# An attention and FFN block on eight cores: inputs by partition, and the first stage ordered around them

## The chip, the cores and the metric

The kernel runs on the 8 NeuronCores of one Trainium2 chip, all with the same program and no exchange between them. The metric is the device time in microseconds of the slowest core. Two groups of four cores (0 to 3, 4 to 7) are the two dies.

## What is computed

`x` is (4, 512, 128) float32. The layer norm of x goes through an attention block (16 heads of 64, with norms of its own ahead of q, k and v, a mask that adds -999 to one entry, a small MLP), the result is normed and added to x, and the same is done with a gated FFN whose weights are -1, 0 and 1:

```python
def _forward(x, ...):
    q = (_ln(x, lnq_s, lnq_b) @ Wq + bq)      # k and v alike, 16 heads of 64
    scores = jnp.einsum('bhqd,bhkd->bhqk', q, k) / SMAX
    p = jax.nn.softmax(scores + mask, axis=-1)
    att = jnp.einsum('bhqk,bhkd->bhqd', p, v)
    h = att @ Wo + bo + x
    m = jax.nn.gelu(_ln(h, lnm_s, lnm_b) @ W1 + b1) @ W2 + b2
    return m + h
x = x + _layernorm(_L0_attn_ref(_layernorm(x), ...))
x = x + _layernorm(_L0_ffn_ref(_layernorm(x), ...))
```

## The kernel before

Each core has 256 query tokens (two tiles of 128) and the 512 tokens of their batch as keys (four tiles). The 16 heads are taken in 8 pairs. The program is written by hand for each engine, with a semaphore for each product; an instruction waits only for what its `wait_ge` names, and each engine works strictly in the order of its own text. Float32 products are made exact by splitting values into a high and a low part.

**Transfers.** SP's queue issues `x`, `wk`, `wq`, `wv`, eleven pieces of `wf`, `wo`, `w1m`, `w2m` (L214 to L222). ScalarE's queue issues `ident`, `vec` (all per-partition vectors, one column each, L576) and `rows` (three rows of 128 for all partitions, L577).

**First stage.** TensorE multiplies the identity with itself 34 times (`START_PRODUCTS`, L395) while it waits for `z`. VectorE takes the absolute values of the value norm's scale and bias into `zb` (L761 to L763), then the statistics of `x` (L768, L771), and asks GpSimd for the root (L708). It makes `z`, the normed x (L777), and `xb`, the residual with the bias `bo` (L781, L784). TensorE transposes z into two banks (L408); VectorE makes `zk` from one (L788), ScalarE `zq` and `zv` from the other (L588, L590). Then come keys and queries of pair 0 (L238, L252; high parts `kh`, `qh` by ScalarE, L597, L601; low parts `kl`, `ql` by VectorE, L796, L801). The values are scaled by a bound: VectorE reduces `wv` to `w_top` (L791), multiplies it with `zb` (L792), TensorE sums over partitions (L414), and VectorE makes `v_scales` (L848, L849). The values are eight tiles of 128 x 512: a product on TensorE into one of four banks (L270), its high part by ScalarE (L624), its low part by VectorE (L834). All eight are done before the loop, with the scores of pair 0, keys and queries of pair 1 between them. GpSimd makes the constants (L699 to L704), the root, and the low parts of weights and z (L714), which wait for `xb`.

**The loop.** Step i makes on TensorE the keys of pair i + 2 (L231, a split product), the scores for the maxima of pair i + 1 (L289), the shifted scores of pair i (L319), queries of i + 2, the maxima's transposition (L301), the product of probabilities and values of pair i - 1 (L341 to L343). VectorE takes the maxima (L806) in two halves, low parts, `low_max` (L841, a look at a piece of `wf`), the shift (L813). ScalarE takes exponents (L609) and their high parts (L617), GpSimd the low parts of the probabilities (`plo`, L721). `done(ins)` makes VectorE wait for its own instruction.

The lines of the step's order on VectorE:

```python
if is_pair(i + 1):
    maxima(i + 1, 1)
if is_pair(i):
    low_halves(i)
if is_pair(i + 2):
    queries_lo(i + 2)
if is_pair(i + 1):
    shift_rows(i + 1)
```

Of the kernel before, what the change touches and what calls it, by code (L numbers as in the profile page):

```python
# [41 lines left out]
START_PRODUCTS, FILL_PRODUCTS, NORM_PRODUCTS, TWO_NORMS_PRODUCTS = 34, 6, 13, 18  # L42
# [40 lines left out]
PV_END = 2 * QT * V1  # L83
BOUND = SC + 1
# [5 lines left out]
def build(nc, a, out):  # L90
    with ExitStack() as stack:
# [9 lines left out]
        ident = tensor("ident", [P, P])  # L101
        ident_r = tensor("ident_r", [P, P], F32R)
        vec = tensor("vec", [P, VCOLS])
# [29 lines left out]
        ones = tensor("ones", [P, P])  # L133
# [31 lines left out]
        names = ("x_in vec_in ident_in rows_in wk_in wq_in wv_in wo_in mlp_in ffn_in "  # L165
# [20 lines left out]
        def queries_at(j):  # L186

            return ps[:, PV if j < 2 else KQ, 0:OWN_TOKENS]

# [21 lines left out]
        with nc.Block() as block:  # L211
            @block.sync
            def _(sp):
                sp.dma_start(x[:], a["x"].rearrange("(t p) d -> p t d", p=P)).then_inc(s["x_in"], 16)  # L214
                sp.dma_start(wk[:], a["wk"]).then_inc(s["wk_in"], 16)
                sp.dma_start(wq[:], a["wq"]).then_inc(s["wq_in"], 16)
                sp.dma_start(wv[:], a["wv"]).then_inc(s["wv_in"], 16)
                for g in range(FFN_GROUPS):
                    sp.dma_start(wf[:, g, :], a["wf"][:, g, :]).then_inc(s["ffn_in"], 16)
                sp.dma_start(wo[:], a["wo"]).then_inc(s["wo_in"], 16)  # L220
                sp.dma_start(w1m[:], a["w1m"]).then_inc(s["mlp_in"], 16)
                sp.dma_start(w2m[:], a["w2m"]).then_inc(s["mlp_in"], 16)  # L222
                sp.wait_ge(s["res_made"], 1)
                sp.dma_start(out.rearrange("(t p) d -> p t d", p=P), res[:]).then_inc(s["stored"], 16)
                sp.wait_ge(s["stored"], 16)

            @block.tensor
            def _(pe):
# [34 lines left out]
                def value_tile(n):  # L263

                    if n == 0:
                        pe.wait_ge(s["zv_made"], 1)
                        pe.wait_ge(s["wv_in"], 16)
                    if n >= ST_BANKS:
                        pe.wait_ge(s["v_lo"], n - ST_BANKS + 1)
                    pe.matmul(ps[:, n % ST_BANKS, :], zv[:, tile(n // 2)], wv[:, n % 2 * 512:n % 2 * 512 + 512],  # L270
                              start=True, stop=True).then_inc(s["v_out"], 1)
# [32 lines left out]
                def shifted(j, g):  # L304

                    u = j % SLOTS
                    if g == 0:
                        pe.wait_ge(s["kl_made"], j + 1)
                        pe.wait_ge(s["ql_made"], j + 1)
                        pe.wait_ge(s["shift_made"], j + 1)  # L310
                        if j == 0:
                            pe.wait_ge(s["v_lo"], 2 * KT)
                    if j:
                        pe.wait_ge(s["exp_made"], 2 * (j - 1) + g + 1)
                    for t in range(2):
                        at = tile(2 * g + t)
                        for n, (w, m) in enumerate(((kh[u], qh[u]), (kl[u], qh[u]), (kh[u], ql[u]), (k_row, shift[j % 2]))):
                            for h in A_B:
                                ins = pe.matmul(ps[:, ST + 2 * g + h, t * OWN_TOKENS:(t + 1) * OWN_TOKENS],  # L319
                                                w[HALF[h], at], m[HALF[h], :], start=n == 0, stop=n == 3)  # L320
                    ins.then_inc(s["st_out"], 1)

                def values(j, h):
                    u = j % 2
                    if j == 0 and h == 0:
                        pe.wait_ge(s["ones_set"], 1)
                        pe.wait_ge(s["ql_made"], 2)
# [75 lines left out]
                pe.wait_ge(s["ident_in"], 16)  # L403
# [23 lines left out]
                value_tile(7)  # L427

                for i in STEPS:
# [144 lines left out]
            def _(act):  # L574
                act.dma_start(ident[:], a["ident"]).then_inc(s["ident_in"], 16)
                act.dma_start(vec[:], a["vec"]).then_inc(s["vec_in"], 16)  # L576
                act.dma_start(rows[:], a["rows"].unsqueeze(0).to_broadcast([P, len(ROWS), D])).then_inc(s["rows_in"], 16)  # L577
# [7 lines left out]
                act.wait_ge(s["vec_in"], 16)  # L585
# [34 lines left out]
                def values_hi(n):  # L620
                    if n == 0:
                        act.wait_ge(s["v_scales_set"], 1)
                    act.wait_ge(s["v_out"], n + 1)
                    act.activation(val[:, n // 2, n % 2 * 8:n % 2 * 8 + 8, 0:HD],  # L624
                                   ps[:, n % ST_BANKS, :].rearrange("p (g w) -> p g w", w=HD), ACT.Identity,
                                   scale=v_scales[:, 0:1]).then_inc(s["v_hi"], 1)
# [16 lines left out]
                for n in range(5, 8):  # L643
# [46 lines left out]
            def _(pool):  # L690
# [5 lines left out]
                pool.wait_ge(s["ident_in"], 16)  # L696
                pool.tensor_copy(ident_r[:], ident[:]).then_inc(s["ident_set"], 1)
                pool.wait_ge(s["vec_in"], 16)
# [7 lines left out]
                pool.wait_ge(s["half_set"], 1)  # L706
                pool.wait_ge(s["v_asked"], 2)
                pool.tensor_tensor(ry[:], rv[:], half[:].to_broadcast([P, KT + QT]), ALU.pow).then_inc(s["v_rooted"], 1)  # L708

                pool.wait_ge(s["xb_made"], 1)  # L710
# [38 lines left out]
            def _(dve):  # L749
# [9 lines left out]
                dve.memset(ones[:], 1.0)  # L759
                dve.wait_ge(s["vec_in"], 16)  # L760
                done(dve.scalar_tensor_tensor(zb[:], col("lnv_b"), -1.0, col("lnv_b"), ALU.mult, ALU.max))  # L761
                done(dve.scalar_tensor_tensor(zs[:], col("lnv_s"), -1.0, col("lnv_s"), ALU.mult, ALU.max))
                done(dve.scalar_tensor_tensor(zb[:], zs[:], Z_TOP, zb[:], ALU.mult, ALU.add))  # L763
# [10 lines left out]
                dve.tensor_scalar(rv[:, KT:KT + QT], mv[:, 0:QT, 1], EPS, None, ALU.add).then_inc(s["v_asked"], 1)  # L774
                dve.wait_ge(s["v_rooted"], 1)
# [3 lines left out]
                dve.wait_ge(s["rows_in"], 16)  # L779
                for t in range(QT):  # L780
                    ins = dve.tensor_scalar(xb[:, t, :], x[:, t, :], mv[:, t, 0:1], ry[:, KT + t:KT + t + 1],  # L781
                                            ALU.subtract, ALU.mult)
                done(ins)
                dve.tensor_tensor(xb[:], xb[:], row("bo").unsqueeze(1).to_broadcast([P, QT, D]), ALU.add).then_inc(s["xb_made"], 1)  # L784

# [4 lines left out]
                dve.wait_ge(s["wv_in"], 16)  # L790
                done(dve.tensor_reduce(w_top[:], wv[:], AX, ALU.max, apply_absolute_value=True))  # L791
                dve.tensor_tensor(w_top[:], w_top[:], zb[:], ALU.mult).then_inc(s["bound_parts"], 1)  # L792
# [38 lines left out]
                def values_lo(n):  # L831
                    dve.wait_ge(s["v_hi"], n + 1)
                    at = val[:, n // 2, n % 2 * 8:n % 2 * 8 + 8, :]
                    dve.scalar_tensor_tensor(at[:, :, V_LO:VW], ps[:, n % ST_BANKS, :].rearrange("p (g w) -> p g w", w=HD),  # L834
# [11 lines left out]

                dve.wait_ge(s["bound_out"], 1)
# [17 lines left out]
                for n in range(5, 8):  # L865
                    values_lo(n)

                for i in STEPS:
# [4 lines left out]
                    if is_pair(i + 1):  # L873
                        maxima(i + 1, 1)
                    if is_pair(i):
# [109 lines left out]
def layouts(inputs):  # L985
# [7 lines left out]
    def blocks(w):  # L993
# [6 lines left out]
             "w2m": blocks(attn("W2")), "wf": np.concatenate(groups, axis=1), "ident": np.eye(P, dtype=np.float32),  # L1000
             "rows": np.stack([attn("bo"), attn("b2"), ffn("w3_s")])}
# [23 lines left out]
```

## Time and profile before

| | |
|---|---|
| median of 3 runs | 120.67 us (120.44 to 121.29) |
| profiled execution, its time | 120.89 us |
| its span on the slowest core (3) | 118.7 us |
| spans of the cores | 112.6 to 118.7 us |
| busy on core 3: TensorE, its weight loads, VectorE, ScalarE, GpSimd | 98.1, 76.8, 80.8, 68.7, 50.3 us |
| moved by DMA | 6.10 MB in 3692 packets |

A span runs from a core's first to its last instruction; the time of the execution is 2.2 us longer. The attention loop with the first stage takes up the first 70% of the span, and the tail is a sequence of small dependent pieces. The granted clock is that of TensorE, as a share of 2.4 GHz.

### The profile page before, as it was taken

The numbers are of one execution on the slowest core, as the hardware profiler recorded it, in microseconds if no ns is written. First come the engines' busy times: TensorE is split into PE (matmuls) and PEld (weight loads), VectorE is DVE, ScalarE is ACT, GpSimd is POOL, SyncE is SP. The second block draws the span as 40 slices with busy tenths as digits, with TensorE's granted clock in tenths as the row PEclk, the third lists the DMA queues.
The fourth block names the chain that finished last, engine by engine and source line by source line (L and its number), as shares of the span: only waits on it lengthen the run. The fifth ranks groups of instructions, "written<-read, shape, count | busy, mean of one in ns | idle before, by whom it ended". The sixth has DMA issues, their size and how long they took to land.

```text
span 118.7 us, 2551 instructions; the slowest of 8 cores (112.6 to 118.7 us)
## 1 busy us (share of the span) xinstructions
PE 98.1 (83%) x1027; PEld 76.8 (65%) x1027; DVE 80.8 (68%) x169; ACT 68.7 (58%) x95; POOL 50.3 (42%) x48
## 2 busy tenths in 40 slices
PE   0693389989896999999999989999997996899920
PEld 0692235335485787879696979998945536789810
DVE  0007684698994969888897986578458463867862
ACT  2116046565679796869696969279803952942500
POOL 3006273900009685767758486324031032524520
PEclk9999955899999999999999999999999999999997
DMA  1999998910000000000000000000000000000001
GB/s 47 197 245 253 356 256 229 317 52 0 0 6 0 0 8 0 0 6 3 0 6 0 6 0 0 6 0 0 6 0 0 0 0 0 6 0 0 3 6 44
DMA packets 3692, 6.10 MB, mean 51 GB/s; under 512 B 480, under 2 KB 1760, under 8 KB 3680
## 3 DMA queue, kind: packets, MB, share of 16 engines
q1 hardware_dynamic: 3248, 5.64, 16.9%
q10 hardware_dynamic: 432, 0.29, 1.3%
q8 instruction: 9, 0.15, 0.5%
q14 instruction: 3, 0.02, 0.1%
HBM read 5.80 MB, written 0.13 MB: 50 GB/s over the span
## 4 chain that ended last, share of the span: by engine, by line
PE 49%; DVE 26%; DMA 6%; issue 5%; POOL 5%; ACT 4%; POOLq 1%; ACTq 0%; DVEq 0%
DVE neg L806 8%; DMA vec<-in_vec 6%; PE ps L231 6%; PE ps L319 6%; PE ps L270 6%; PE ps L289 5%; PE ps L382 3%; PE ps L341 3%; PE ps L342 2%; PE ps L343 2%; PE ps L395 2%; PE ps L490 2%; PE ps L496 2%; POOL plo L721 2%; DVE val L834 2%
## 5 line engine op out<-in xcount | busy, mean ns | idle before, releaser
L721 POOL TENSOR_TENSOR plo<-p,phi 128x1024 f16<-128x1024 f32 x14 | 29.9, 2139 | 27.7 <-ACT phi L617 23.4
L806 DVE TENSOR_REDUCE neg<-ps 128x2 fp32r<-128x1024 f32 x16 | 19.6, 1225 | 4.3 <-PE ps L292 3.7
L609 ACT ACTIVATE p<-ps 128x1024 f32<-128x1024 f32 x16 | 16.3, 1021 | 9.2 <-PE ps L319 8.9
L617 ACT ACTIVATE phi<-p 128x1024 f16<-128x1024 f32 x15 | 15.9, 1058 | 1.1
L395 PE MATMUL ps<-ident 128*128 128x128 f32 x58 | 9.1, 319 | 4.0 <-DMA ident<-in_ident 4.0
L341 PE MATMUL ps<-val,phi 128*128 128x65 f16 x112 | 11.7, 193 | 0.0
L342 PE MATMUL ps<-val,phi 128*128 128x64 f16 x112 | 11.7, 194 | 0.0
L343 PE MATMUL ps<-val,plo 128*128 128x65 f16 x112 | 11.6, 192 | 0.0
L395 PEld LDWEIGHTS ps<-ident 128*128 128x128 f32 x58 | 8.3, 169 | 4.0 <-DMA ident<-in_ident 4.0
L341 PEld LDWEIGHTS ps<-val,phi 128*128 128x128 f16 x112 | 10.3, 96 | 0.2
L342 PEld LDWEIGHTS ps<-val,phi 128*128 128x128 f16 x112 | 10.3, 97 | 0.1
L343 PEld LDWEIGHTS ps<-val,plo 128*128 128x128 f16 x112 | 10.3, 99 | 0.0
L319 PE MATMUL ps<-qh,kh 64*128 64x256 f32 x64 | 9.8, 300 | 0.5 <-DVE val L834 0.5
L289 PE MATMUL ps<-kh,qh 64*128 64x512 f32 x32 | 8.0, 494 | 1.7 <-DVE neg L806 1.7
L319 PE MATMUL ps<-ql,kh 64*128 64x256 f32 x64 | 9.2, 279 | 0.0
L270 PE MATMUL ps<-wv,zv 128*128 128x512 f32 x16 | 9.2, 705 | 0.0
L319 PE MATMUL ps<-qh,kl 64*128 64x256 f32 x64 | 9.2, 278 | 0.0
L319 PE MATMUL ps<-shift,k_row 64*128 64x256 f32 x64 | 9.1, 276 | 0.0
L624 ACT ACTIVATE val<-ps,v_scales 128x512 f16<-128x512 f32 x8 | 5.5, 687 | 4.2 <-PE ps L270 4.2
L289 PEld LDWEIGHTS ps<-kh,qh 64*128 64x128 f32 x32 | 3.0, 183 | 7.2 <-DVE neg L806 3.7
L834 DVE SCALAR_TENSOR_TENSOR val<-ps,v_scales,val 128x512 f16<-128x512 f32 x8 | 5.9, 748 | 2.2 <-ACT val L624 1.9
L399 PE MATMUL ps<-phi 128*128 128x512 f16 x31 | 7.2, 380 | 0.1
(170 smaller groups left out, 245.5 us busy)
## 6 DMA issues: line engine op xcount, KB each, us to landing
wf<-in_wf SPq DMA_DIRECT2D x11, 256.0 KB, 11.2
wqk<-in_wk SPq DMA_DIRECT2D x1, 512.0 KB, 7.3
wqk<-in_wq SPq DMA_DIRECT2D x1, 512.0 KB, 9.0
wv<-in_wv SPq DMA_DIRECT2D x1, 512.0 KB, 10.7
wo<-in_wo SPq DMA_DIRECT2D x1, 512.0 KB, 13.8
x<-in_x SPq DMA_DIRECT2D x1, 256.0 KB, 3.7
rows<-in_rows ACTq DMA_DIRECT2D x1, 192.0 KB, 9.7
w1m<-in_w1m SPq DMA_DIRECT2D x1, 128.0 KB, 12.7
```

What stands on the lines that cost most here:

```text
L270: pe.matmul(ps[:, n % ST_BANKS, :], zv[:, tile(n // 2)], wv[:, n % 2 * 512:n % 2 * 512 + 512], start=True, stop=True).then_inc(s["v_out"], 1)
L289: ins = pe.matmul(ps[:, SC + h, :], qh[u][HALF[h], tile(t)], kh[u][HALF[h], :], start=True, stop=t > 0)
L319: ins = pe.matmul(ps[:, ST + 2 * g + h, t * OWN_TOKENS:(t + 1) * OWN_TOKENS], w[HALF[h], at], m[HALF[h], :], start=n == 0, stop=n == 3)
L341: pe.matmul(dst, ph, v[:, 0:V1], start=t == 0, stop=False)
L342: pe.matmul(dst[:, 0:HD], ph, v[:, V_LO:VW], start=False, stop=False)
L343: ins = pe.matmul(dst, pl, v[:, 0:V1], start=False, stop=t == KT - 1)
L395: pe.transpose(ps[:, WARM, 0:P], ident[:], ident[:])
L609: act.activation(p32[g][:].rearrange("p h t n -> p (h t n)"), ps[:, ST + 2 * g:ST + 2 * g + 2, :].rearrange("p b n -> p (b n)"), ACT.Exp, ...
L617: act.activation(phi[j % 2][:, g].rearrange("p h t n -> p (h t n)"), p32[g][:].rearrange("p h t n -> p (h t n)"), ACT.Copy).then_inc(s["ph ...
L721: pool.tensor_tensor(plo[j % 2][:, g], p32[g][:], phi[j % 2][:, g], ALU.subtract).then_inc(s["plo_pool"], 1)
L806: dve.tensor_reduce(neg[j % 2][:, t, :].rearrange("p (h w) -> p h w", h=2)[:, :, 0], ps[:, SC:SC + 2, :], AX, ALU.max, negate=True).then_i ...
L834: dve.scalar_tensor_tensor(at[:, :, V_LO:VW], ps[:, n % ST_BANKS, :].rearrange("p (g w) -> p g w", w=HD), v_scales[:, 0:1], at[:, :, 0:HD] ...
```

## The change

- **Inputs.** The host lays `x` out as 128 rows of 512 numbers, one for each partition (128 packets of 2 KB instead of 512 of 512 B). `ident` and `vec` become one tensor, `given`, 128 x 183, the only transfer in ScalarE's queue. `rows` moves to SP's queue, behind `wv` and ahead of `wf`.
- **First stage.** `zb` comes behind the request for the root. GpSimd takes the root ahead of the constants, and the low parts wait for `zk` instead of `xb`. `xb` moves into step 0 of the loop, behind the second half of the maxima.
- **Value bound.** The product of `w_top` and `zb` on VectorE goes; TensorE multiplies them as it sums, `w_top` as the stationary operand broadcast over 128 columns, behind value tile 0 instead of ahead of it. The reduction of `wv` is followed by `kl` and `ql` of pair 0, and `v_scales` come after these.
- **Last value tile.** Tile 7 is made in step 0: its product in bank `PV` behind the queries of pair 2, the high part behind the exponents, the low part behind the shift. The first product of probabilities and values waits for it.
- `START_PRODUCTS` is 28 instead of 34.

```diff
-START_PRODUCTS, ... = 34, 6, 13, 18
+START_PRODUCTS, ... = 28, 6, 13, 18
+LAST_TILE = 2 * KT - 1
-        ident = tensor("ident", [P, P])
+        given = tensor("given", [P, P + VCOLS])
+        ident, vec = given[:, 0:P], given[:, P:P + VCOLS]
+        def value_bank(n):
+            return n % ST_BANKS if n < LAST_TILE else PV
-                sp.dma_start(x[:], a["x"].rearrange("(t p) d -> p t d", p=P)).then_inc(s["x_in"], 16)
+                sp.dma_start(x[:].rearrange("p t d -> p (t d)"), a["x"]).then_inc(s["x_in"], 16)
                 sp.dma_start(wv[:], a["wv"]).then_inc(s["wv_in"], 16)
+                sp.dma_start(rows[:]..., a["rows"].to_broadcast([P, len(ROWS) * D])).then_inc(s["rows_in"], 16)
@@ TensorE
+                    if n == LAST_TILE:
+                        pe.wait_ge(s["ql_made"], 2)
-                            pe.wait_ge(s["v_lo"], 2 * KT)
+                            pe.wait_ge(s["v_lo"], LAST_TILE)
+                value_tile(0)
                 pe.wait_ge(s["bound_parts"], 1)
-                pe.matmul(ps[:, BOUND, 0:1], ones[:], w_top[:], start=True, stop=True).then_inc(s["bound_out"], 1)
-                value_tile(0)
+                pe.matmul(ps[:, BOUND, 0:1], w_top[:].to_broadcast([P, P]), zb[:], start=True, stop=True).then_inc(s["bound_out"], 1)
-                value_tile(7)
                     if is_pair(i + 2):
                         queries(i + 2)
+                    if i == 0:
+                        value_tile(LAST_TILE)
@@ ScalarE
-                act.dma_start(ident[:], a["ident"]).then_inc(s["ident_in"], 16)
-                act.dma_start(vec[:], a["vec"]).then_inc(s["vec_in"], 16)
-                act.dma_start(rows[:], ...).then_inc(s["rows_in"], 16)
+                act.dma_start(given[:], a["given"]).then_inc(s["given_in"], 16)
                         exp(i, 1)
                         probabilities_hi(i, 1)
+                    if i == 0:
+                        values_hi(LAST_TILE)
@@ GpSimd
+                pool.wait_ge(s["v_asked"], 2)
+                pool.tensor_tensor(ry[:], rv[:], half[:]..., ALU.pow).then_inc(s["v_rooted"], 1)
                 (the constants)
-                pool.wait_ge(s["xb_made"], 1)
+                pool.wait_ge(s["zk_made"], 1)
@@ VectorE
-                (zb, zs, zb: ahead of the statistics)
+                (zb, zs, zb: behind the request for the root)
-                (xb: ahead of zk)
-                done(dve.tensor_reduce(w_top[:], wv[:], AX, ALU.max, apply_absolute_value=True))
-                dve.tensor_tensor(w_top[:], w_top[:], zb[:], ALU.mult).then_inc(s["bound_parts"], 1)
+                dve.tensor_reduce(w_top[:], wv[:], AX, ALU.max, apply_absolute_value=True).then_inc(s["bound_parts"], 1)
+                keys_lo(0)
+                queries_lo(0)
                 dve.wait_ge(s["bound_out"], 1)
                 (v_scales)
-                keys_lo(0)
-                queries_lo(0)
                     if is_pair(i + 1):
                         maxima(i + 1, 1)
+                    if i == 0:
+                        dve.wait_ge(s["rows_in"], 16)
+                        (xb: two halves, done, the sum with bo)
                     if is_pair(i):
                         low_halves(i)
                     ...
                     if is_pair(i + 1):
                         shift_rows(i + 1)
+                    if i == 0:
+                        values_lo(LAST_TILE)
```

## Rows read from the trace of the kernel before

**Rows 1.** Cores: span and mean granted clock.

```profile
core 2: 112.7 us, clock 0.981
core 3: 118.7 us, clock 0.964
```

**Rows 2.** Page, part 4: the chain that ended last, largest shares by line.

```profile
DVE neg L806 8%; DMA vec<-in_vec 6%; PE ps L231 6%; PE ps L319 6%; PE ps L270 6%; PE ps L289 5%; PE ps L382 3%; PE ps L341 3%; PE ps L342 2%; PE ps L343 2%; PE ps L395 2%; PE ps L490 2%; PE ps L496 2%; POOL plo L721 2%; DVE val L834 2%
```

**Rows 3.** DMA issues, core 3: transfer, queue, count, KB, us from issue to landing.

```profile
wv<-in_wv SPq DMA_DIRECT2D x1, 512.0 KB, 10.7
...
x<-in_x SPq DMA_DIRECT2D x1, 256.0 KB, 3.7
...
ident<-in_ident ACTq DMA_DIRECT2D x1, 64.0 KB, 3.2
vec<-in_vec ACTq DMA_DIRECT2D x1, 27.5 KB, 7.6
```

**Rows 4.** DMA issues, core 2.

```profile
vec<-in_vec ACTq DMA_DIRECT2D x1, 27.5 KB, 3.5
```

**Rows 5.** Timeline, core 3, first stage: start, us, engine, line, instruction [idle before, releaser].

```profile
9.65 0.88 DVE L768 BATCH_NORM_STATS2 stat<-x 128x6 f32<-128x128 f32 x4
...
13.76 0.60 DVE L781 TENSOR_SCALAR xb<-x,mv,ry 128x128 f32<-128x128 f32 x2
13.90 1.23 PE L408 MATMUL ps<-ident,z 128*128 128x128 f32 x8 [4.09 <-DVE z L777]
14.40 0.43 DVE L784 TENSOR_TENSOR xb<-xb,rows 128x256 f32<-128x256 f32 x1
...
14.90 2.35 POOL L714 TENSOR_TENSOR wkl<-wqk,wkh 128x1024 fp32r<-128x1024 f32 x1 [2.21 <-DVE xb L784]
...
16.70 0.57 DVE L792 TENSOR_TENSOR w_top<-w_top,zb 128x1 f32<-128x1 f32 x1
```

**Rows 6.** Windows, core 3: busy by engine, then granted clock, DMA share, GB/s.

```profile
16.00:21.00 5.00, 5.00 (x9) 2.60 (x9) 2.60 (x6) 2.64 (x6) 2.56 (x3) 0.50 0.88 216
```

**Rows 7.** Timeline, core 2, first stage and first maxima of step 0.

```profile
4.01 6.53 PE L395 MATMUL ps<-ident 128*128 128x128 f32 x34 [4.01 <-DMA ident<-in_ident]
...
10.38 1.04 PE L408 MATMUL ps<-ident,z 128*128 128x128 f32 x8
...
13.11 0.69 ACT L597 ACTIVATE kh<-ps,vec 128x512 fp32r<-128x512 f32 x1
...
14.34 0.73 DVE L796 SCALAR_TENSOR_TENSOR kl<-ps,vec,kh 128x512 fp32r<-128x512 f32 x1
...
15.09 1.49 ACT L624 ACTIVATE val<-ps,v_scales 128x512 f16<-128x512 f32 x2
...
26.00 1.22 DVE L806 TENSOR_REDUCE neg<-ps 128x2 fp32r<-128x1024 f32 x1
```

**Rows 8.** Timeline, core 3, end of the first stage and step 0.

```profile
27.82 2.74 PE L270 MATMUL ps<-wv,zv 128*128 128x512 f32 x6
...
29.60 2.47 DVE L834 SCALAR_TENSOR_TENSOR val<-ps,v_scales,val 128x512 f16<-128x512 f32 x3
...
31.98 1.22 DVE L806 TENSOR_REDUCE neg<-ps 128x2 fp32r<-128x1024 f32 x1
...
34.93 0.68 DVE L841 TENSOR_REDUCE low_max<-wf 128x1 f32<-128x512 uint16 x1
...
35.65 2.14 POOL L721 TENSOR_TENSOR plo<-p,phi 128x1024 f16<-128x1024 f32 x1 [11.69 <-ACT phi L617]
...
35.97 0.48 DVE L801 SCALAR_TENSOR_TENSOR ql<-ps,vec,qh 128x256 fp32r<-128x256 f32 x1 [0.36 <-ACT qh L601]
...
36.60 0.47 PE L231 MATMUL ps<-zkh,wkh 128*128 128x512 f32 x1 [1.09 <-DVE ql L801]
...
36.89 1.06 ACT L617 ACTIVATE phi<-p 128x1024 f16<-128x1024 f32 x1
...
38.03 1.23 DVE L806 TENSOR_REDUCE neg<-ps 128x2 fp32r<-128x1024 f32 x1 [1.24 <-PE ps L292]
```

More of the change, by code:

```diff
@@ L217, in _ @@
                 sp.dma_start(wv[:], a["wv"]).then_inc(s["wv_in"], 16)
+                sp.dma_start(rows[:].rearrange("p r d -> p (r d)"), a["rows"].to_broadcast([P, len(ROWS) * D])).then_inc(s["rows_in"], 16)
                 for g in range(FFN_GROUPS):
@@ L267, in value_tile @@
                         pe.wait_ge(s["wv_in"], 16)
-                    if n >= ST_BANKS:
+                    if ST_BANKS <= n < LAST_TILE:
                         pe.wait_ge(s["v_lo"], n - ST_BANKS + 1)
-                    pe.matmul(ps[:, n % ST_BANKS, :], zv[:, tile(n // 2)], wv[:, n % 2 * 512:n % 2 * 512 + 512],
+                    pe.matmul(ps[:, value_bank(n), :], zv[:, tile(n // 2)], wv[:, n % 2 * 512:n % 2 * 512 + 512],
                               start=True, stop=True).then_inc(s["v_out"], 1)
@@ L642, in _ @@
                 queries_hi(1)
-                for n in range(5, 8):
+                for n in range(5, LAST_TILE):
                     values_hi(n)
@@ L695, in _ @@
                 pool.memset(mask_row[:, 1:P + 1].bitcast(F32), 0.0)
-                pool.wait_ge(s["ident_in"], 16)
+                pool.wait_ge(s["given_in"], 16)
                 pool.tensor_copy(ident_r[:], ident[:]).then_inc(s["ident_set"], 1)
-                pool.wait_ge(s["vec_in"], 16)
+                pool.wait_ge(s["half_set"], 1)
+                pool.wait_ge(s["v_asked"], 2)
+                pool.tensor_tensor(ry[:], rv[:], half[:].to_broadcast([P, KT + QT]), ALU.pow).then_inc(s["v_rooted"], 1)
+                pool.wait_ge(s["given_in"], 16)
                 pool.tensor_copy(k_row[:, 0:S - 1], col("one_row").to_broadcast([P, S - 1]))
@@ L778, in _ @@
                 ins.then_inc(s["z_made"], 1)
[L779 to L784, printed above, removed]
                 dve.wait_ge(s["z_turned"], 1)
@@ L864, in _ @@
                 queries_lo(1)
-                for n in range(5, 8):
+                for n in range(5, LAST_TILE):
                     values_lo(n)
@@ L874, in _ @@
                         maxima(i + 1, 1)
+                    if i == 0:
+                        dve.wait_ge(s["rows_in"], 16)
+                        for t in range(QT):
+                            ins = dve.tensor_scalar(xb[:, t, :], x[:, t, :], mv[:, t, 0:1], ry[:, KT + t:KT + t + 1],
+                                                    ALU.subtract, ALU.mult)
+                        done(ins)
+                        dve.tensor_tensor(xb[:], xb[:], row("bo").unsqueeze(1).to_broadcast([P, QT, D]), ALU.add).then_inc(s["xb_made"], 1)
                     if is_pair(i):
@@ L999, in layouts @@
     given = {"wq": attn("Wq"), "wk": attn("Wk"), "wv": attn("Wv"), "wo": blocks(attn("Wo")), "w1m": attn("W1"),
-             "w2m": blocks(attn("W2")), "wf": np.concatenate(groups, axis=1), "ident": np.eye(P, dtype=np.float32),
-             "rows": np.stack([attn("bo"), attn("b2"), ffn("w3_s")])}
+             "w2m": blocks(attn("W2")), "wf": np.concatenate(groups, axis=1),
+             "rows": np.concatenate([attn("bo"), attn("b2"), ffn("w3_s")])[None]}
     return {name: np.ascontiguousarray(w) for name, w in given.items()}, np.concatenate(vectors)
@@ L1014 @@
         mine = np.concatenate([x[core // 2, own:], x[core // 2, :own]])
+        by_partition = mine.reshape(KT, P, D).transpose(1, 0, 2).reshape(P, KT * D)
         vec = np.concatenate([vectors, np.stack(constants(core))]).T
-        given = {"x": np.ascontiguousarray(mine), "vec": np.ascontiguousarray(vec), **shared}
+        first = np.concatenate([np.eye(P, dtype=np.float32), vec], axis=1)
+        given = {"x": np.ascontiguousarray(by_partition), "given": np.ascontiguousarray(first), **shared}
         maps.append({f"in_{name}": w for name, w in given.items()})
```

31 lines of the change are left out of this document (12 added, 19 removed).

## The prediction, made before the changed kernel ran

> **What bounds the kernel now.** I read the spans of the cores first. They don't agree: core 2 ends at 112.7 us and the slowest, core 3, at 118.7 [rows 1]. The page has core 3. In the shares of its chain the second entry is not arithmetic: it is the landing of `vec`, 6% of the span [rows 2]. Next I read the DMA issues. On core 3 the small `vec` is issued at 1.2 and lands 7.6 us later, so at 8.8; `x`, nine times as large, lands 3.7 after its issue at 0.7, at 4.4 [rows 3]. On core 2 `vec` lands after 3.5 us, at 4.7 [rows 4]. VectorE waits for `vec` with its first useful instruction and has the statistics of `x` queued behind it, so on core 3 they start at 9.65 although `x` is there at 4.4 [rows 5].
>
> That lateness is paid twice. The transposes of z on TensorE start at 13.90 on core 3 and at 10.38 on core 2: 3.52 us. On core 3 TensorE idles 4.09 us ahead of them [rows 5], and after that its granted clock is 0.50, 1.2 instead of 2.4 GHz [rows 6]; on core 2 it goes from the identity products straight on [rows 7]. The first maxima of step 0 (of pair 1) start 15.62 after the transposes on core 2 (26.00), 18.08 after them on core 3 (31.98) [rows 7, 8]. So the half clock costs 2.46, and both together 5.98 of the 6.0 us between the cores. Behind that point the cores run alike (118.7 - 31.98 = 86.72; 112.7 - 26.00 = 86.70). Core 2 is thus already a measurement of most of this change. I call the start of the transposes T, and work from core 2: the span is T + 102.3.
>
> **Part 1: the inputs.** `ident` and `vec` become one transfer, first in ScalarE's queue, and VectorE no longer needs it before the statistics. `ident` in that place lands 3.2 after its issue [rows 3]. The merged one has 92 KB instead of 64 and shares the engines with `x`, so I bound its landing by `ident` (3.9) and by `x` (4.4) and take 4.4, since the two start together. `x` has 128 packets for 512 and shouldn't be later. Then the statistics start at 4.4, and by core 3's distance (9.65 to 13.90, 4.25) z is there at 8.7. It is no longer z that decides T then, but the identity products: on core 2, 34 of them take 6.53 [rows 7], and its T of 10.38 is their end. Six fewer save at most 6 x 0.19 (the mean of the 34) and at least 6 x 0.13 (eight transposes take 1.04, at the faster pace that the last ones have too); I take 0.7, as it is the last that go. Starting at 4.4 instead of 4.0 gives up to 0.4 back. T = 10.38 - 0.7 + 0.4 = 10.1; the bounds are 9.3 (z just in time, nothing lost) and 10.9.
>
> The transfer of `rows` goes into SP's queue behind `wv` and ahead of the eleven of `wf`, and its first reader moves to step 0. Everything behind it is issued about half a microsecond later; their first reader is `low_max` at 34.93 [rows 8]. Cost nothing. `wk`, `wq` and `wv` lose a competitor, which helps below.
>
> On GpSimd the square root goes ahead of the constants. The six small copies now run beside z, from about 7.5; their first reader, the first scores, comes at some T + 5 = 15. If each were as long as `w_top`'s 0.57 [rows 5] they would end at 11. Nothing. GpSimd's low parts wait for zk instead of `xb`: some 0.5 later, and `zkl` waits for ScalarE anyway.
>
> VectorE's three tiny instructions for `zb` lie in the wait for the root. A row says what they could meet there: the product `w_top` took 0.57 and ended at 17.27 when GpSimd's `wkl` ended at 17.25 [rows 5]. If `zb` has to wait for the root like this, z comes 0.4 later, and if z itself has to wait for the first constant, 0.6 more: 9.7, still ahead of T.
>
> **Part 2: the value bound.** The product with `zb` leaves VectorE (0.57, off the path: the keys' and queries' products follow each other on TensorE meanwhile), and the reading of the bound goes behind `kl` and `ql`. On core 2 `kh` is there at 13.80, and ScalarE starts the first value tile at 15.09, T + 4.71, held up only by its own queue [rows 7]. Now `kl` and `ql` take VectorE from T + 3.42 for 0.7 + 0.5, then two small instructions and their waits, 0.35: `v_scales` stand at T + 5.0. That is 0.3 later than ScalarE could go on, and VectorE's first low part, the maxima behind it and all up to step 0 move with it: **+0.30** (0 to 0.5). It needs `wv` by T + 2.2 = 12.3, as the reduction of `wv` (1.2) now stands ahead of `kl`. On core 3 it landed at 2.25 + 10.7 = 12.95 [rows 3]. With 192 KB of some 2.1 MB ahead of it gone, and 384 packets, I expect about a microsecond less. So it just fits.
>
> **Part 3: the last value tile.** Three low parts took 2.47 ahead of step 0 [rows 8], two take 0.82 less, and TensorE's tile ahead of keys(2) goes as well: **-0.82** (0.6 to 0.86).
>
> **Part 4: what step 0 gets.** VectorE gets `xb`: the two halves and the sum took 13.76 to 14.83, some 1.0 [rows 5]. It goes where `low_max` stood, at 34.93, and `low_max` (0.68) then ends at 36.6; `ql` for pair 2, which had waited to 35.97, starts 0.62 later, and keys(3) on TensorE, 36.60 before, waits for it. TensorE's own value tile (three took 2.74, so 0.9) hides in the 1.09 that it idled there. Then VectorE has the last low part queued ahead of the next maxima. It waits for ScalarE, where the high part stands behind the exponent's copy that ends at 37.95, so 38.6; the low part runs 38.6 to 39.3, while the scores for the maxima are there at 38.65. The maxima start at 39.3 instead of 38.03 [rows 8]: **+1.27** (1.0 to 1.4). TensorE's next scores wait for these maxima, and nothing later gives that back: the maxima and TensorE alternate from pair to pair, and core 3 carried its whole delay of 6 us to the end [rows 1].
>
> **Sum.** Core 2's 112.7 - 0.3 (T 10.1 for 10.38) + 0.30 - 0.82 + 1.27 = 113.2 us. All cores should be like this, with the late ones of the products the slowest. The profiled execution took 120.89 us for its span of 118.7, 2.2 more; so 115.4, and against the median of the runs (120.67, 0.2 lower) **115.2 us**. Of the 5.5 us, 6.0 are the late `vec` with its low clock and 0.3 the earlier T; parts 2 to 4 together cost 0.75.
>
> **The rivals.** *A. `xb` meets GpSimd.* The sum in `xb` reads two tiles of SBUF, like `w_top`. In step 0 it would start 0.64 after the first half (13.76 to 14.40), at 35.57, and GpSimd's `plo` of 2.14 starts at 35.65 [rows 5, 8]. If `plo` comes first, it ends at 37.7, the sum at 38.1 and `low_max` at 38.8; keys(3) start 0.63 behind `ql`, at 39.4, and the maxima 1.43 after them at 40.8: 1.5 more than above, 116.7 us. VectorE is 0.08 ahead by these rows, thin. I give it 0.25. The Trainium skill (SBUF — State Buffer, section "SBUF: two separate sides") says so outright: the pair of ports that VectorE and GpSimd share is locked for a whole instruction by whichever comes first. By that rule, with `plo` first, the time is 116.7, and with the sum first `plo` starts 0.4 late and costs nothing; the trace agrees with the lock, by the 0.57 of `w_top`.
>
> *B. `wv` becomes the bound.* If the reduction waits for it, as it would at core 3's 12.95 [rows 3], all behind is 0.7 late: 115.9. For it: it is one of the last to land of what the first stage needs. Against it: less is ahead of it. 0.12.
>
> *C. T is earlier.* If the products are as quick as the transposes and `x` a little earlier, T is 9.3 to 9.6: 114.6. 0.13.
>
> *D. The other side: the merged transfer lands where `vec` did.* It has nothing ahead of it in its queue, as `ident` had nothing, but if it lands at 8.8, TensorE's first product does too, T is 8.8 + 5.4 = 14.2, and with core 3's half clock (+2.46) the span is 102.3 + 14.2 + 0.75 + 2.46 = 119.7, and the time 121.9; slower than now from a landing at about 7.8, without the low clock not before 10. 0.03.
>
> *E. Nothing comes of it:* z is late on some core for another reason, TensorE idles, and the half clock stays, giving 113.2 + 2.46 to 118.7: 118 to 120.5 us. 0.05, as the 4.09 of idle time goes.
>
> **The numbers.** The forecast has 0.42, A 0.25, C 0.13, B 0.12, E 0.05, D 0.03. The range from 114.0 (C with `xb` cheaper than its row) to 117.2 (A with T at 10.6) leaves out D and E and the rims. Changes under 1% can't be told from none here. Faster by over 1%: all but D and the upper half of E, 0.95; within 1% 0.03, slower 0.02.
>
> **What would show it.** The statistics start at about 4.4 on every core, the spans of the cores lie within 2 us of each other, and the clock shows no 0.50 before 100 us. Transposes at 9.3 to 10.5, directly behind the products. First value tile on ScalarE 5.0 after them. The maxima of pair 2 start 7.3 after those of pair 1 (6.05 before); 8.8 means rival A, and the `xb` sum then lasts some 2.5 and ends with `plo`. Above all I'd be wrong if the cores with the late `vec` weren't the ones that set the time in the unprofiled runs, or if the merged transfer were late.

## The result and the profile after

The changed kernel takes 115.26 us (median of four comparable runs, 114.94 to 115.84) where the one before takes 120.72: a ratio of 0.9547, with a 95% interval of 0.9496 to 0.9599, so it is faster by 4.5%. Four further executions of the changed kernel, in which two or four cores ran at a granted clock of about 0.83, took 120.8 to 121.8 us; such executions, which several of the variants below have too, are left out everywhere, and such cores are not read where a profile holds them. The profiled execution took 115.84 us for a span of 113.7. Predicted were 115.2 for the median, 115.4 for the profiled execution and a span of 113.2.

The spans by core of the changed kernel:

```profile
core 2: 113.7 us, clock 0.982
...
core 6: 111.7 us, clock 0.978
```

The 6 us between the cores of [rows 1] are down to 2.0. The landing of `vec` is gone from the chain that ended last (page, part 4); in its place stand the identity products (L402) and the landing that the first 28 of them wait for:

```profile
DVE neg L803 8%; PE ps L402 8%; PE ps L326 6%; PE ps L235 5%; PE ps L296 4%; DMA given<-in_given 3%; DVE val L831 3%; PE ps L389 3%; PE ps L348 3%; PE ps L349 3%; PE ps L350 3%; PE ps L277 2%; PE ps L498 2%; PE ps L504 2%; POOL plo L729 2%
```

The timeline of core 2, the slowest, first stage (to set beside [rows 5, 7]):

```profile
4.55 0.87 DVE L771 BATCH_NORM_STATS2 stat<-x 128x6 f32<-128x128 f32 x4 [4.55 <-DMA x<-in_x]
4.75 6.13 PE L402 MATMUL ps<-given 128*128 128x128 f32 x28 [4.75 <-DMA given<-in_given]
...
6.39 0.16 DVE L781 SCALAR_TENSOR_TENSOR zb<-zs,zb 128x1 f32<-128x1 f32 x1
...
7.54 0.61 POOL L711 CAST k_row<-given 128x511 fp32r<-128x511 f32 x1
7.71 1.51 DVE L784 TENSOR_SCALAR z<-x,mv,ry 128x128 f32<-128x128 f32 x4 [1.15 <-POOL ry L708]
...
10.72 1.04 PE L415 MATMUL ps<-given,z 128*128 128x128 f32 x8
...
12.09 1.21 DVE L845 TENSOR_REDUCE w_top<-wv 128x1 f32<-128x1024 f32 x1
...
14.84 0.47 DVE L798 SCALAR_TENSOR_TENSOR ql<-ps,given,qh 128x256 fp32r<-128x256 f32 x1
...
15.62 1.27 ACT L630 ACTIVATE val<-ps,v_scales 128x512 f16<-128x512 f32 x2 [0.29 <-DVE v_scales L850]
...
25.68 1.22 DVE L803 TENSOR_REDUCE neg<-ps 128x2 fp32r<-128x1024 f32 x1
...
28.64 0.59 DVE L877 TENSOR_SCALAR xb<-x,mv,ry 128x128 f32<-128x128 f32 x2
29.27 0.43 DVE L880 TENSOR_TENSOR xb<-xb,rows 128x256 f32<-128x256 f32 x1
29.36 4.51 POOL L729 TENSOR_TENSOR plo<-p,phi 128x1024 f16<-128x1024 f32 x2 [9.99 <-ACT phi L623]
30.21 0.47 DVE L798 SCALAR_TENSOR_TENSOR ql<-ps,given,qh 128x256 fp32r<-128x256 f32 x1
30.83 0.47 PE L235 MATMUL ps<-zkh,wkh 128*128 128x512 f32 x1 [0.85 <-DVE ql L798]
31.56 0.67 ACT L630 ACTIVATE val<-ps,v_scales 128x512 f16<-128x512 f32 x1
32.26 0.75 DVE L831 SCALAR_TENSOR_TENSOR val<-ps,v_scales,val 128x512 f16<-128x512 f32 x1 [1.25 <-ACT val L630]
32.93 1.22 DVE L803 TENSOR_REDUCE neg<-ps 128x2 fp32r<-128x1024 f32 x1
```

The statistics start when `x` is there and wait for nothing else. z is ready at 9.22 (7.71 + 1.51) and the transposes start at 10.72 without an idle time: T is the end of the products. On core 3 alone z comes last: it is ready at 8.94 and T is 9.00. Over the eight cores the statistics start at 3.6 to 4.9 (about 4.4 had been predicted) and the transposes at 8.8 to 10.7 (9.3 to 10.5), and the granted clock is 1.00 from 4 to 100 us on every core, as predicted. The stretch that ran at clock 0.50 on core 3 before [rows 6] now reads (windows, core 2; the clock is the third number from the end):

```profile
16.00:21.00 5.00, 3.72 (x15) 1.55 (x13) 4.56 (x6) 2.95 (x5) 3.37 (x3) 1.00 0.99 295
```

The account, in the prediction's own terms, between core 2 before (112.7) and core 2 after (113.7):

| term | predicted | measured | from |
|---|---|---|---|
| T | -0.3 | +0.34 | 10.38 to 10.72 |
| first value tile on ScalarE (counted in the next line) | +0.30 | +0.19 | T + 4.71 to T + 4.90 |
| maxima of pair 1 (parts 2 and 3 together) | -0.52 | -0.66 | T + 15.62 to T + 14.96 |
| maxima of pair 2 less those of pair 1 | +1.27 | +1.20 | 6.05 to 7.25 |
| from the maxima of pair 2 to the end | 0 | +0.1 | 80.66 to 80.77 |

### The profile page after: what moved, and what is told of

Same layout as the page of the kernel before. It is cut to its first block, busy times and chain, and to the rows that moved or that the text cites. A ratio compares the mean times of both kernels' runs of the same rounds, so it can differ in the third digit from the quotient of the medians.

```text
span 113.7 us, 2536 instructions; the slowest of 8 cores (111.7 to 113.7 us)
## 1 busy us (share of the span) xinstructions
PE 95.3 (84%) x1021; PEld 75.7 (67%) x1021; DVE 79.9 (70%) x167; ACT 68.4 (60%) x95; POOL 50.5 (44%) x48
## 4 chain that ended last, share of the span: by engine, by line
PE 50%; DVE 26%; ACT 7%; issue 6%; POOL 4%; DMA 3%; POOLq 1%; DVEq 0%
DVE neg L803 8%; PE ps L402 8%; PE ps L326 6%; PE ps L235 5%; PE ps L296 4%; DMA given<-in_given 3%; DVE val L831 3%; PE ps L389 3%; PE ps L348 3%; PE ps L349 3%; PE ps L350 3%; PE ps L277 2%; PE ps L498 2%; PE ps L504 2%; POOL plo L729 2%
## 5 line engine op out<-in xcount | busy, mean ns | idle before, releaser
L402 PE MATMUL ps<-given 128*128 128x128 f32 x52 | 9.4, 352 | 4.8 <-DMA given<-in_given 4.8
L402 PEld LDWEIGHTS ps<-given 128*128 128x128 f32 x52 | 8.6, 188 | 4.8 <-DMA given<-in_given 4.8
L348 PEld LDWEIGHTS ps<-val,phi 128*128 128x128 f16 x112 | 10.3, 96 | 0.2
L349 PEld LDWEIGHTS ps<-val,phi 128*128 128x128 f16 x112 | 10.3, 97 | 0.1
L350 PEld LDWEIGHTS ps<-val,plo 128*128 128x128 f16 x112 | 10.3, 99 | 0.0
L277 PE MATMUL ps<-wv,zv 128*128 128x512 f32 x16 | 8.1, 607 | 0.0
L838 DVE TENSOR_REDUCE low_max<-wf 128x1 f32<-128x512 uint16 (+1 forms) x9 | 7.2, 795 | 0.0
## 6 DMA issues: line engine op xcount, KB each, us to landing
wf<-in_wf SPq DMA_DIRECT2D x11, 256.0 KB, 10.3
```

The source lines that it names most:

```text
L277: pe.matmul(ps[:, value_bank(n), :], zv[:, tile(n // 2)], wv[:, n % 2 * 512:n % 2 * 512 + 512], start=True, stop=True).then_inc(s["v_out"], 1)
L348: pe.matmul(dst, ph, v[:, 0:V1], start=t == 0, stop=False)
L349: pe.matmul(dst[:, 0:HD], ph, v[:, V_LO:VW], start=False, stop=False)
L350: ins = pe.matmul(dst, pl, v[:, 0:V1], start=False, stop=t == KT - 1)
L402: pe.transpose(ps[:, WARM, 0:P], ident[:], ident[:])
```

## The experiments

Times are medians of comparable runs, ratios are to the kernel before. Each diff is against the changed kernel unless it says otherwise.

### Which edit brings the gain

**merge_only** is the kernel before with `ident` and `vec` in one transfer, and nothing else.

```diff
 (against the kernel before)
-act.dma_start(ident[:], a["ident"]).then_inc(s["ident_in"], 16)
-act.dma_start(vec[:], a["vec"]).then_inc(s["vec_in"], 16)
+act.dma_start(given[:], a["given"]).then_inc(s["given_in"], 16)
```

> The kernel before with one edit: ident and vec as one transfer, first in ScalarE's queue; rows stays behind it there, x keeps its 512 packets, the order of all engines is that of before (34 products). Theory: the late landing of vec is what the 6 us are, so this alone gives the gain. Transfer lands at 4.0 to 4.7, statistics start 0.9 after it (the three zb instructions), 34 products end at about 11, T 10.7 to 11.2, no low clock, span 113.0 to 113.5, time 115.2 to 115.6. Rival: the order of the first stage or x by partition is needed too, and this gives 117.5 or more.

115.91 us, 0.9583 [0.9499, 0.9666]: the whole gain within what can be told. Core 4 has the latest T, and its landing:

```profile
5.57 5.98 PE L395 MATMUL ps<-given 128*128 128x128 f32 x34 [5.57 <-DMA given<-in_given]
...
11.38 1.04 PE L408 MATMUL ps<-given,z 128*128 128x128 f32 x8
```

The cores with an early T gain nothing by it, as they then wait for `wv`, which lands 9.6 to 10.5 us after its issue here and 7.7 to 8.6 us in the changed kernel. On core 0 (T 9.05, same view) the maxima of pair 1 start at T + 17.1, on core 4 at T + 15.4:

```profile
12.34 1.22 DVE L790 TENSOR_REDUCE w_top<-wv 128x1 f32<-128x1024 f32 x1 [1.52 <-DMA wv<-in_wv]
```

**two_transfers** is the opposite: the changed kernel, its order and all, with `ident` and `vec` apart again.

```diff
-act.dma_start(given[:], a["given"]).then_inc(s["given_in"], 16)
+act.dma_start(ident, a["ident"]).then_inc(s["given_in"], 16)
+act.dma_start(vec, a["vec"]).then_inc(s["vec_in"], 16)
```

> The changed kernel with one edit undone: ident and vec as two transfers again, vec second in ScalarE's queue (rows no longer behind it). If vec again lands with wk, at 8 to 9, then by my theory the new order makes it nearly harmless: zb and z wait for it, statistics and root don't. zb 8.7 to 9.3, z to 10.6, T about 10.8, span about the changed kernel's or up to 0.5 more, time 115.3 to 116.0. Rival: a late vec costs what it cost before, whatever the order, because TensorE idles and its clock falls: 119 to 121. Third: vec now lands early, and nothing changes, 115.2.

The two comparable runs gave 115.62 and 116.14. `vec` was late again (landing after 6.2 to 7.3 us), and it cost next to nothing, since `zb`, its first reader on VectorE, lies behind the statistics now. On core 1 it does hold up z, and z sets T, but a T of 10.44 is no later than that of the slowest core of the changed kernel, 10.72 (timeline, core 1):

```profile
8.38 0.16 DVE L780 SCALAR_TENSOR_TENSOR zb<-given 128x1 f32<-128x1 f32 x1 [2.76 <-DMA given<-in_vec]
...
9.26 1.12 DVE L785 TENSOR_SCALAR z<-x,mv,ry 128x128 f32<-128x128 f32 x4
...
10.44 1.09 PE L415 MATMUL ps<-given,z 128*128 128x128 f32 x8 [0.17 <-DVE z L785]
```

So the edit has two cures for one fault, and either is enough: read `vec` later, or let it land earlier. The second is shown alone, by merge_only; two_transfers keeps the rest of the change besides the later reading, which was not run by itself.

### Fewer identity products

**start_20** sets the products to 20, so that z alone decides T.

```diff
-START_PRODUCTS, ... = 28, ...
+START_PRODUCTS, ... = 20, ...
```

> The changed kernel with 20 identity products instead of 28. Theory: T is the end of the products on the slow cores (10.72 on core 2, while z is ready at 9.2), so 8 fewer bring T to 9.2 to 9.8, and the time falls by 0.8 to 1.2, to 114.2. Rival 1: the landing of wq or wv bounds then, gain under 0.4. Rival 2: the pace of TensorE isn't up yet when the transposes come, first products slower, gain under 0.3 or a loss.

115.74 us, 0.9529 [0.941, 0.9648]; not to be told from the changed kernel, and with 114.67 to 116.66 in its four runs wider spread. T did come early, 8.4 to 9.6, directly behind z on every core. But on core 6 the granted clock fell at 20 us, and the maxima of pair 1, at T + 17.0, were as late as if T had been 11 (windows, core 6):

```profile
17.00:20.00 3.00, 1.83 (x8) 1.10 (x9) 3.00 (x5) 1.31 (x2) 1.13 (x2) 1.00 1.04 302
20.00:24.00 4.00, 4.00 (x9) 1.92 (x8) 2.31 (x5) 1.28 (x3) 0.00 (x0) 0.57 0.91 220
```

### `xb` in step 0, and GpSimd

**low_max_first** puts `low_max` ahead of `xb`, so that `xb` starts 0.7 later and GpSimd's `plo` can be first.

```diff
+if is_pair(i):
+    low_halves(i)
 if i == 0:
 ...
-if is_pair(i):
-    low_halves(i)
```

> The changed kernel with low_max and xb swapped in step 0, same work. With a lock between VectorE's sum of two SBUF tiles and GpSimd's plo, the sum now starts 0.6 behind plo instead of 0.1 ahead of it and waits for its end: the sum lasts about 1.8 instead of 0.4, maxima of pair 2 start 8.6 to 8.8 after those of pair 1 (7.25 in the changed kernel), time 116.6 to 116.8. Rival, no lock that matters: 7.25 as before, time 115.2.

117.78 us, 0.9701 [0.9621, 0.9781]. From the maxima of pair 1 to those of pair 2 it took 8.4 to 8.7 us on cores 0 to 5, for 7.25, and the step behind that 7.0 to 7.4 us, for 6.28: the granted clock fell on all six (0.66 from 33 to 38 us on core 3). Timeline, core 1:

```profile
29.92 2.40 DVE L879 TENSOR_SCALAR xb<-x,mv,ry 128x128 f32<-128x128 f32 x2
30.05 2.19 POOL L729 TENSOR_TENSOR plo<-p,phi 128x1024 f16<-128x1024 f32 x1 [9.96 <-ACT phi L623]
32.36 0.43 DVE L882 TENSOR_TENSOR xb<-xb,rows 128x256 f32<-128x256 f32 x1
...
33.33 0.47 PE L235 MATMUL ps<-zkh,wkh 128*128 128x512 f32 x1 [2.66 <-DVE ql L798]
```

The halves of `xb`, 0.59 otherwise, end at 32.32 behind `plo`, which ended at 32.24. Taken singly, the first half took 0.34 from 29.92 and the second, which started behind `plo`, 2.15 from 30.18. So rival A's mechanism exists, and it catches not the sum alone: a half, which reads one tile, waits too. It cost 2.5 us (117.78 for 115.26), where the prediction had 1.5: the low clock in the step behind it was left out. In the changed kernel the sum starts at 29.27 and `plo` at 29.36; the margin on which the prediction put 0.25 is 0.09 (0.08 to 0.10 over the eight cores), and it held.

**xb_in_gap** puts `xb` behind step 0's shift, and the last value tile's low part behind the first maxima of step 1, out of the way of keys(3).

```diff
+if i == 1:
+    values_lo(LAST_TILE)
 ...
 if i == 0:
-    values_lo(LAST_TILE)
+    (the two halves of xb and the sum, moved here)
```

> The changed kernel with two moves on VectorE in the loop, same work: xb goes from behind the maxima to behind the shift of step 0, where VectorE idles 1.25 us, and the low part of the last value tile goes behind the first maxima of step 1 instead of ahead of them. Theory: these two are all of the 1.2 us by which the maxima of pair 2 are late (7.25 after those of pair 1 instead of 6.05); the sum in xb now meets plo and waits for its end, so 6.2 to 6.3 are left, and the time falls by 0.8 to 1.0, to 114.3. Rival: the delay is TensorE's own, by the value tile in step 0 (0.9 us); then the maxima stay at 7.0 or later.

One comparable run, 117.07 us, no interval: slower, not faster. From pair 1 to pair 2 it took 8.38 (cores 0, 1, 6 and 7), and the step behind that 7.8 to 9.0 us on three of these four, for 6.28. **gap_and_scales** has this and the edit of scales_first (below).

> Both edits together, xb in the gap with the low part behind the maxima, and v_scales first. Theory: the savings add, 1.0 to 1.2 us, 114.1 against 115.3 of the changed kernel. Rival: VectorE, now with the low part between the maxima of step 1, makes the second half of the maxima or ql of pair 3 late, and gives half of it back: 114.8.

Six runs gave 117.72 to 119.54 us, with a median of 119.28: 4 us slower than the changed kernel, not 1.2 faster. Timeline, core 1:

```profile
28.50 2.14 POOL L729 TENSOR_TENSOR plo<-p,phi 128x1024 f16<-128x1024 f32 x1 [9.55 <-ACT phi L623]
29.55 1.43 DVE L885 TENSOR_SCALAR xb<-x,mv,ry 128x128 f32<-128x128 f32 x2
...
30.86 2.13 POOL L729 TENSOR_TENSOR plo<-p,phi 128x1024 f16<-128x1024 f32 x1 [0.23 <-ACT phi L623]
31.02 2.27 DVE L888 TENSOR_TENSOR xb<-xb,rows 128x256 f32<-128x256 f32 x1
33.21 1.21 DVE L803 TENSOR_REDUCE neg<-ps 128x2 fp32r<-128x1024 f32 x1
...
34.47 0.50 PE L296 MATMUL ps<-kh,qh 64*128 64x512 f32 x2 [2.60 <-DVE neg L803]
```

My theory had asked only whether VectorE idles there. It does, but GpSimd doesn't: `xb` met both `plo`s, 1.43 for 0.59 and 2.27 for 0.43, and TensorE idled 2.60 us behind it. On four of the eight cores, this one among them, the clock stayed at 1.00 and the next step took 6.28. On the other four, the two slowest cores among them, the clock fell and that step took 7.7 to 9.1. Core 7, which ends at 117.0 for core 1's 113.9, idled 2.61 us at the same place (windows):

```profile
34.00:40.00 6.00, 5.19 (x49) 4.78 (x50) 4.28 (x6) 2.04 (x4) 2.15 (x1) 0.53 0.00 0
```

### The value bound

**scales_first** lets TensorE make the bound ahead of the first value tile, and VectorE read it ahead of `kl` and `ql`.

```diff
-keys_lo(0)
-queries_lo(0)
 dve.wait_ge(s["bound_out"], 1)
 ...
+keys_lo(0)
+queries_lo(0)
```

> The changed kernel with the bound's sum on TensorE ahead of value tile 0 and v_scales ahead of kl and ql again (VectorE's product stays away). Theory: ScalarE starts value tile 0 at T + 4.7 instead of T + 4.9, held by its own queue, and the first maxima and all behind come 0.2 earlier: span 0.2 less, not to be seen in the time. Rival: the order matters more, because TensorE waits for the reduction of wv ahead of tile 0; then T + 5 or later on cores whose wv lands late.

115.15 us, 0.9533 [0.9466, 0.96]. The first value tile starts at T + 4.50 on ScalarE and the maxima of pair 1 at T + 14.55 (seven of the eight cores), both 0.4 earlier than in the changed kernel; in the time this is less than can be told.

### The last value tile

**tile_ahead** takes the tile out of step 0 again and makes it ahead of the loop, as before.

```diff
-for n in range(5, LAST_TILE):
+for n in range(5, 8):
     values_hi(n)
 (likewise values_lo; value_tile(7) behind value_tile(6))
```

> The changed kernel with the last value tile back ahead of the loop on all engines; xb stays in step 0. Theory: the maxima of pair 1 start 0.85 later after the transposes (T + 15.8 for T + 15.0), those of pair 2 follow after 6.7 (0.6 late by xb alone) instead of 7.25. Sum +0.3 us: moving the tile gave 0.3 net, time 115.3 to 115.6, not to be told from the changed kernel's by the time, but by these two distances. Rival: the tile's move gave its whole 0.8, the pair 2 distance stays at 7.25.

116.07 us, 0.9623 [0.9559, 0.9687]. The maxima of pair 1 start at T + 15.79 (+0.83) on four cores, and at T + 15.85 to T + 16.89 on the other four, which reduce `wv` later. Those of pair 2 start 6.56 later on six cores (-0.69): as costed, nearly nothing. But five of the eight cores then have a granted clock of 0.57 to 0.60 from 31 to 35 us, and on four of them the next step takes 7.04 to 7.35 instead of 6.28 (on the fifth this step takes 7.44 instead of 6.56). They are the five with the earliest T, so that the slowest core shows little of it: they end at 113.3 to 113.8, the other three at 113.2 to 113.5. Those three idled for the same 1.61 us ahead of keys(3) and kept their clock. Windows, core 6:

```profile
28.00:31.00 3.00, 1.39 (x8) 0.97 (x7) 2.42 (x7) 2.97 (x4) 2.21 (x1) 1.00 0.00 0
31.00:35.00 4.00, 4.00 (x37) 3.74 (x38) 3.08 (x4) 2.39 (x4) 2.26 (x2) 0.60 0.00 0
```

**tile_ahead_filled** is the same with one product of the size of that tile's in its place in step 0. Nothing reads its result.

```diff
 (against tile_ahead)
+if i == 0:
+    pe.wait_ge(s["ql_made"], 2)
+    pe.matmul(ps[:, PV, :], zv[:, tile(3)], wv[:, 512:1024], start=True, stop=True)
```

> The kernel tile_ahead (the changed kernel with the last value tile ahead of the loop on all engines) with one product more on TensorE, of a value tile's size, in step 0 where the moved tile stands in the changed kernel; nothing reads it. In tile_ahead TensorE idles 1.6 us ahead of keys(3) and on five of eight cores its granted clock was 0.50 from 31 to 35 us. Theory: what the tile's move brings is work for TensorE in that idle time, so the product alone keeps the clock at 1.00, the maxima of pair 3 follow those of pair 2 after 6.3 on every core (7.0 to 7.35 on those five in tile_ahead), and the time is 115.4 to 115.6 against 116.1 in tile_ahead. Rival: the clock falls all the same, time 116.1.

115.14 us, 0.9546 [0.949, 0.9601]. The intervals overlap, so the times alone don't part the two; the records do. The clock is 1.00 on every core, and the next step takes 6.28 to 6.30 on all. Windows, core 6:

```profile
28.00:31.00 3.00, 2.15 (x11) 1.15 (x11) 2.15 (x6) 2.83 (x5) 2.41 (x2) 1.00 0.00 0
31.00:35.00 4.00, 3.72 (x56) 3.26 (x57) 3.58 (x4) 3.02 (x4) 2.40 (x2) 1.00 0.00 0
```

TensorE is busy for 2.15 of the 3 us, for 1.39 without the product. So what the moved tile is worth is this work for TensorE while it waits for VectorE. The two had one recorded profile each; that the clock fell on five cores in one and on none in the other is the evidence.

### A version that beats both

**xb_split** takes scales_first, makes the halves of `xb` right behind z, where [rows 5] had them, and leaves only the sum in step 0; the last low part goes behind the first maxima of step 1.

```diff
 (against scales_first)
 ins.then_inc(s["z_made"], 1)
+for t in range(QT):
+    ins = dve.tensor_scalar(xb[:, t, :], x[:, t, :], mv[:, t, 0:1], ...)
 ...
+if i == 1:
+    values_lo(LAST_TILE)
```

> The changed kernel with v_scales first (as in scales_first), the two halves of xb right behind z, ahead of zk, where VectorE waits for the transposes, only the sum of xb in step 0 where xb stood, and the low part of the last value tile behind the first maxima of step 1. The sum comes 0.6 earlier, well ahead of plo, and GpSimd is idle then. Theory: maxima of pair 1 at T + 14.55, those of pair 2 6.1 to 6.3 after them instead of 7.25, no low clock, so 1.4 us less than the changed kernel: 113.8 to 114.1. Rival 1: the low part between the maxima delays the second half, and half is given back. Rival 2: the halves beside GpSimd's constants hold up zk and T counts from z again: under 0.6 gained.

113.77 us (six runs), 0.9434 [0.9387, 0.9482], an interval that lies wholly below the changed kernel's: 1.5 us less. Timeline, core 1, the slowest (112.5 us, T 11.11):

```profile
9.47 0.59 DVE L787 TENSOR_SCALAR xb<-x,mv,ry 128x128 f32<-128x128 f32 x2
...
25.78 1.22 DVE L807 TENSOR_REDUCE neg<-ps 128x2 fp32r<-128x1024 f32 x1
...
28.73 0.42 DVE L882 TENSOR_TENSOR xb<-xb,rows 128x256 f32<-128x256 f32 x1
...
29.45 2.15 POOL L729 TENSOR_TENSOR plo<-p,phi 128x1024 f16<-128x1024 f32 x1 [9.56 <-ACT phi L623]
...
31.82 1.23 DVE L807 TENSOR_REDUCE neg<-ps 128x2 fp32r<-128x1024 f32 x1 [1.23 <-PE ps L299]
```

Pair 2 comes 6.04 behind pair 1, as before the change, and with T + 14.67 for T + 14.96 that is 1.21 + 0.29 = 1.5 us. The sum is 0.72 ahead of `plo`, no longer 0.09.

**xb_split_24** is xb_split with 24 products at the start.

> As xb_split with 24 identity products instead of 28. Theory: the slowest cores' T is still the products' end, 0.5 earlier: 113.5. Rival: as in start_20, where one core's clock fell between 20 and 24 us and gave it all back, fewer products ahead buy a low clock somewhere: 114 or more.

113.87 us, 0.944 [0.9383, 0.9497]: no further gain. T is 8.6 to 10.3, but on the core with T 8.58 the first value tile starts only at T + 5.88, for T + 4.57 to T + 4.59 on four others.

## Why the prediction came out as it did

The time (115.2 for 115.26), the side and the place of the gain are right, and the forecast case is the one that came. That the time agrees to 0.1 us is luck: a T predicted too early and later parts predicted too dear cancelled. Step by step:

- **What bounds the kernel** held. Before, T was 12.69 to 13.90 on six cores and 9.80 and 10.38 on two; merge_only, which does nothing but cure the landing, gives the whole gain within what can be told, and two_transfers shows that it is the wait for `vec` that counts, not the transfer.
- **Part 1, T**: the mechanism (end of the products) was right, the size off. 10.1 had been predicted, the slowest core had 10.72, with bounds of 9.3 to 10.9. One half is the landing, put at 4.4 for all cores: it was 3.74 to 5.13, and 4.75 on the slowest. The other is "I take 0.7" for six products less: from the first product to T it took 5.97 for 6.37 on core 2, so 0.4. The 0.7 even lay below the least that the prediction had just worked out (6 x 0.13, 0.78), and the measured saving was smaller still. Over the seven cores where the products set T, the same 28 took 4.75 to 5.97 us, the most of them on the slowest core; a mean duration from one core doesn't hold this.
- **Part 1, "Nothing" for GpSimd's constants** missed as a step, though it cost no time. z took 1.51 us beside `k_row`, for 1.12 before and in two_transfers. The tiny `zb` instructions, for which I had allowed a wait for the root, were not held up (0.16 at 6.39, the root running from 6.26 to 7.59). Both stayed hidden behind the products, which end 1.5 after z on the slowest core; only on core 3, one of the two fastest, did z set T.
- **Part 2**: +0.30 predicted. The first value tile moved by +0.19, the maxima of pair 1 by +0.17 (tile_ahead, which leaves part 3 out: T + 15.79 for T + 15.62). scales_first gets 0.4 back, more than these. The reason is core 2 of before, from which I worked: merge_only has the same order, and its cores with a late T start the first value tile at T + 4.50 and the maxima at T + 15.40 (cores 3, 4 and 6), 0.2 earlier than T + 4.71 and T + 15.62. Against those cores the new order costs 0.39 (T + 15.79), and that is what scales_first gets back; my core had 0.2 of another wait in it. Rival B stayed away: on core 2 the reduction of `wv` starts at 12.09, right behind the work ahead of it on VectorE, and `wv` lands 7.7 to 8.6 us after its issue, for 9.5 to 11.1 before.
- **Part 3**: -0.82 predicted, -0.83 by tile_ahead. What the step left out is another worth of the move: the tile fills an idle time of TensorE in step 0, and without it the clock fell on five cores (tile_ahead, tile_ahead_filled). On a core that is up to 1.1 us in the next step; in the time it is 0.8 (116.07 for 115.26), with intervals that overlap. I had costed it as 0.9 us of product that "hides in the 1.09", and not asked what TensorE's idle time does to its clock, though the same reading ([rows 6]) stood at the head of the argument.
- **Part 4**: +1.27 predicted, +1.20 measured, by the chain as told: keys(3) wait for `ql`, the last low part waits for ScalarE (1.25) and the maxima stand behind it. xb_split undoes both and gets the 1.2 back, with TensorE's own tile still in step 0, so the cause is shown, not only its size. tile_ahead parts the two: 0.69 is the last low part, and the 0.5 that stay (6.56 for 6.05) are `xb`.
- **Sum**: against core 2 of before, +0.64 in T and +0.1 at the end were missing, and the terms of parts 2 to 4 came out 0.2 lower than costed, so 113.7 for 113.2. The time of 115.26 agrees better than the span does, because the profiled execution (115.84) was the longest of the four: their slowest cores took 112.8, 113.1, 113.4 and 113.7 us. My estimate from these and from the distances measured behind T is a T of about 10.4 in the middle of them, so 0.3 later than predicted, which the 0.2 of the other parts nearly cancels.
- **The rivals**: A did not come, but low_max_first shows that it would have with `xb` 0.7 later; 1.1 to 1.4 us there, and 0.7 to 1.1 by a lower clock in the step behind it. C was no gain: in start_20 and xb_split_24 an earlier T brought no time that could be told, and on single cores it was lost to a low clock (start_20) or a late first value tile (xb_split_24). D and E did not come; the first product, which waits for the merged transfer, started at 5.13 at the latest.

A theory of my own fell in the experiments: that VectorE's idle time behind the shift was a good place for `xb`. The Trainium skill (SBUF — State Buffer, section "SBUF: two separate sides") states the rule that I applied to the sum alone: whichever of VectorE, in a 2-port performance mode or with two SBUF inputs, and GpSimd starts first keeps the shared ports for its whole instruction. Beside `plo` the traces agree, with 2.15 for a half of `xb` and 2.27 for the sum. Beside two other instructions of GpSimd they don't: `zb`, with two inputs, took 0.16 although the root had started 0.13 ahead of it, and z took its usual 1.12 although a copy of `base` had started 0.17 ahead. The place for a VectorE instruction is to be looked up in GpSimd's timeline as well.

## What to carry to other kernels

When one small input lands late on some cores only, look at who reads it first and what is queued behind that reader; moving the reader and merging the transfer are two cures, and one is enough. Cost a piece of TensorE work that is moved twice: by its duration where it leaves and by what the clock does with the idle time it leaves or fills. Before trusting a distance from one core, see whether another variant has it shorter: a wait that isn't the one in question may be part of it. Before VectorE work is put into a gap, read what GpSimd does in that gap, and split the work so that only the part that must be there is.

## What the runs showed of the hardware

- In the kernel before, the 27.5 KB of `vec` land 3.5 us after their issue on two cores and 6.3 to 7.6 on six, and 6.2 to 7.3 in two_transfers, while the 64 KB ahead of them in the same queue take 2.9 to 3.6 and `x` on the other queue 3.2 to 4.0. In one transfer with `ident` they landed after 3.0 to 4.3 in the changed kernel and 3.1 to 4.8 in merge_only. What makes the small one late was not tried by itself.
- A VectorE `tensor_scalar` with one tile as input (0.34) was held up by GpSimd's `plo` to 2.15. Beside `k_row` z took 1.51, beside the copy of `base` in two_transfers (0.41, from 9.09; z from 9.26) it took 1.12, and a one-column instruction beside the root 0.16. Which GpSimd instructions hold VectorE up stays open.
- The granted clock fell to 1.2 GHz behind a stretch in which TensorE had been busy for 1.39 of 3 us, with 1.61 as its longest wait in it, and stayed at 2.4 GHz with one product more, 2.15 of 3 us. It did so on five of eight cores, with the same instructions on each, and not on the three others, with the same wait of 1.61 us; in gap_and_scales it fell on four of eight. Such a stretch thus shows that the clock can fall, not that it will.
- The same 28 identity products took 4.75 to 5.97 us from the first one to the transposes on the seven cores where nothing else held these up, with a granted clock of 1.00 on all. What makes the difference stays open.
